# Attention steps with all three groups of scores in one run, and the turns of the probabilities behind them

### What is the reference?

```python
def _mla_forward(hidden_states, ...):          # H = 32 heads, NOPE 128, ROPE 64, VD 128
    q = _rmsnorm(hidden_states @ Wq_a, q_a_ln_w) @ Wq_b
    ...
    kv = _rmsnorm(compressed, kv_a_ln_w) @ Wkv_b
    ...
    q_pe = _apply_rope(q_pe, cos, sin)
    k_pe = _apply_rope(k_pe, cos, sin)
    ...
    scores = jnp.einsum('bhqd,bhkd->bhqk', qf, kf) * scale
    scores = jnp.where(causal, scores, jnp.finfo(scores.dtype).min)
    probs = jax.nn.softmax(scores, axis=-1)
    o = jnp.einsum('bhqk,bhkd->bhqd', probs, v)
    o = o.transpose(0, 2, 1, 3).reshape(b, s, H * VD)
    return o @ Wo
...
x = x + 0.5 * ffn(layernorm(x))
x = x + mla(layernorm(x))
x = x + 0.5 * ffn(layernorm(x))
```

### Which lines change?

On TensorE a step no longer alternates between scores and turns: the three groups of scores come in one run, then two groups of turns, the output product and the last turns. On ScalarE the exponentials of all three groups come behind the second copy of turns and ahead of the third. On VectorE the maxima of group 1 stay ahead of the sum of the output product in odd steps and go behind it in even ones. What is computed stays the same.

```diff
--- before.py
+++ after.py
@@ -1105,12 +1105,14 @@
                 value_weights(1)
                 scores(8, 2)
                 for u in STEPS:
-                    for n in range(3):
-                        if u < UNITS:
+                    if u < UNITS:
+                        for n in range(3):
                             scores(u, n)
-                        if n == 2 and out_of(u) is not None:
-                            out_product(out_of(u))
-                        turn_probs(u - 2, n)
+                    turn_probs(u - 2, 0)
+                    turn_probs(u - 2, 1)
+                    if out_of(u) is not None:
+                        out_product(out_of(u))
+                    turn_probs(u - 2, 2)
                     for work, i in fills(u):
                         if work in work_of:
                             work_of[work](i)
@@ -1436,14 +1438,11 @@
                 queries_hi(5, 1)
                 for u in STEPS:
                     probs_turned(u - 2, 0)
-                    if u < UNITS:
-                        exponentials(u, 0)
                     probs_turned(u - 2, 1)
                     if u < UNITS:
-                        exponentials(u, 1)
+                        for n in range(3):
+                            exponentials(u, n)
                     probs_turned(u - 2, 2)
-                    if u < UNITS:
-                        exponentials(u, 2)
                     if u % 2 == 0 and u // 2 + 1 < N_PB:
                         for h in range(2):
                             queries_hi(u // 2 + 1, h)
@@ -1889,14 +1888,15 @@
                 for u in STEPS:
                     if u < UNITS:
                         row_max(u, 0)
+                    if u < UNITS and u % 2 == 1:
                         row_max(u, 1)
                     if u in (UNITS - 3, UNITS - 1, UNITS):
                         normalize(u - 1)
-                    if u < UNITS and u % 2 == 1:
-                        row_max(u, 2)
                     if out_of(u) is not None:
                         add_out(out_of(u))
                     if u < UNITS and u % 2 == 0:
+                        row_max(u, 1)
+                    if u < UNITS:
                         row_max(u, 2)
                     if u < UNITS and u not in (UNITS - 3, UNITS - 1):
                         normalize(u - 1)
```

### What does the profiler show before the change?

One profiled execution on the slowest core, in us unless ns is written; L12 is line 12 of the kernel. 1 busy time (PEld: TensorE's weight loads), 2 busy tenths in 40 slices (PEclk: granted clock), 3 DMA queues, 4 the chain that ended last, 5 costly groups with the idle time before them and its releaser, 6 DMA issues.

```text
span 880.5 us, 13287 instructions
## 1 busy us (share of the span) xinstructions
PE 867.1 (98%) x4731; PEld 698.3 (79%) x4731; DVE 547.5 (62%) x1469; ACT 474.5 (54%) x1196; POOL 238.8 (27%) x286
## 2 busy tenths in 40 slices
PE   8999999999999999999999999999999999999998
PEld 7788888888876878787777778787877788888886
DVE  7877563444788777777777777777776821232222
ACT  4333222345689887878788878887876201010010
POOL 3002132140325443544344434534340130000000
PEclk9999999999999999999999999999999999999999
DMA  9984411100201011101110111010016910000001
GB/s 318 353 352 188 170 31 51 57 1 0 75 8 58 33 50 48 49 1 50 49 48 1 48 49 48 18 33 28 28 65 257 420 48 0 1 35 15 1 0 48
DMA packets 17938, 69.00 MB, mean 78 GB/s; under 512 B 2128, under 2 KB 4336, under 8 KB 15056
## 3 DMA queue, kind: packets, MB, share of 16 engines
q1 hardware_dynamic: 17360, 67.08, 20.6%
q10 hardware_dynamic: 512, 1.07, 0.4%
HBM read 48.74 MB, written 19.40 MB: 77 GB/s over the span
## 4 chain that ended last, share of the span: by engine, by line
PE 91%; DVE 5%; ACT 1%; issue 1%; DMA 1%; POOL 0%; SPq 0%; ACTq 0%; POOLq 0%
PE bank L683 26%; PE bank L696 13%; PE bank L916 13%; PE bank L988 9%; PE bank L961 8%; PE bank L940 7%; PE bank L851 2%; PE bank L871 2%; PE bank L873 2%; PE bank L872 2%; PE bank L875 2%; PE bank L874 2%; PE bank L750 1%; PE bank L840 1%; DVE PR L1733 1%; DVE stat L1475 1%
## 5 line engine op out<-in xcount | busy, mean ns | idle before, releaser
L683 PE MATMUL bank<-XT,W 128*128 128x512 f32 x1040 | 247.4, 391 | 1.1 <-ACT XT L1137 0.8
L683 PEld LDWEIGHTS bank<-XT,W 128*128 128x128 f32 x1040 | 193.6, 188 | 41.8 <-issue 1.0
L1302 ACT ACTIVATE PR<-PR,low 128x512 f32<-128x512 f32 (+3 forms) x256 | 143.2, 561 | 52.7 <-DVE low L1733 51.9
L562 POOL TENSOR_TENSOR QF<-QF,SB 64x512 f32<-64x512 f32 x64 | 82.2, 1284 | 222.5 <-DVE SB L1717 220.0
L1733 DVE CUSTOM_DVE_ANT_0 PR<-bank,mask 128x512 f32<-128x512 f32 (+3 forms) x256 | 114.8, 484 | 17.1 <-PE bank L916 16.5
L1172 ACT ACTIVATE S<-bank 128x512 f32<-128x512 f32 x40 | 23.9, 598 | 168.1 <-PE bank L683 168.1
L696 PE MATMUL bank<-W,HH 128*128 128x512 f32 x352 | 109.6, 392 | 1.4 <-issue 1.4
L1558 DVE TENSOR_TENSOR H<-bank,S 128x512 f32<-128x512 f32 x40 | 27.6, 689 | 131.9 <-PE bank L683 131.7
L1313 ACT COPY PT<-bank 128x512 f32<-128x512 f32 (+1 forms) x192 | 96.5, 506 | 23.5 <-PE bank L940 22.7
L940 PE MATMUL bank<-ident,PR 128*128 128x128 f32 x640 | 102.0, 275 | 1.3 <-DVE PR L1744 1.3
L988 PE MATMUL bank<-WVO,OT 128*128 128x512 f32 x384 | 98.6, 394 | 0.0
(11 more groups left out here) (153 smaller groups left out, 1242.7 us busy)
## 6 DMA issues: line engine op xcount, KB each, us to landing
w_scratch<-W SPq DMA_DIRECT2D x11, 1536.0 KB, 7.2
W<-w_scratch SPq DMA_DIRECT2D x11, 1536.0 KB, 10.2
PV<-in_pair_v SPq DMA_DIRECT2D x16, 576.0 KB, 3.8
WF<-in_ffn_w SPq DMA_DIRECT2D x10, 768.0 KB, 13.8
PQ<-in_pair_q SPq DMA_DIRECT2D x16, 448.0 KB, 4.5
WF<-in_lora_j SPq DMA_DIRECT2D x10, 144.0 KB, 12.5
xres<-in_x SPq DMA_DIRECT2D x4, 256.0 KB, 5.4
xres<-in_x SPq DMA_DIRECT2D x1, 1024.0 KB, 15.4
```

What stands on the lines that cost most here:

```text
L562: nc.gpsimd.tensor_tensor(QF[r, h, :], QF[r, h, :], SB2[r, :], ALU.add).then_inc(s_qadd, 1)
L683: mm = pe.matmul(b[:], W[slot(j, n)][:, 2 * i + w, k * P:(k + 1) * P], XT[:, x, k, :], start=((k, w, x) == order[0]), stop=((k, w, x) == o ...
L1302: nc.scalar.activation(PR[u % 4][:, i:i + N], PR[u % 4][:, i:i + N], ACT.Exp, bias=low[:, u % 4, q:q + 1], scale=-1.0, accum_out=sums[:, u ...
```

### How long did it take before?

| what | value |
|---|---|
| median of 3 runs | 882.72 us (882.49 to 882.85) |
| the profiled execution, its own time | 882.26 us |
| its span in the profile | 880.5 us, granted TensorE clock 1.0 |
| TensorE matmuls, busy | 867.1 us (98%) |
| TensorE weight loads, busy | 698.3 us (79%) |
| VectorE, busy | 547.5 us (62%) |
| ScalarE, busy | 474.5 us (54%) |
| GpSimd, busy | 238.8 us (27%) |
| chain of work that ended last | TensorE 91%, VectorE 5%, ScalarE 1% |

### What did the forecast say?

The prediction took TensorE to bound the attention steps. Its terms, -0.08 and +0.09 us a step, came to about nothing over 55 steps, with no new wait; it forecast 882.2 us, range 879.8 to 885.8 us.

### What happened to the run time?

The kernel needs nearly the same time, 0.32% more.

The changed kernel takes 885.55 us (median of 8 runs, 885.31 to 885.76) against 882.73 us before in the same comparison: a ratio of 1.0032, interval 1.0022 to 1.0043. It is slower by 2.8 us, where 882.2 us and "the same" as the likeliest case had been forecast.

The account below looks back on a forecast made before the run.

Parts of the forecast that it names:

- "the same": Whole kernel: time neither faster nor slower than before, given a chance of 0.41, against 0.33 for faster and 0.26 for slower.
- TensorE bounds the steps: Attention steps, 400 to 670 us: TensorE busy for all 270.00 us, against VectorE's 202.10 and ScalarE's 217.45 us of work.
- merging two runs removes one start behind transposes: TensorE's scores in a step: one start behind transposes fewer, a gain of 0.08 us.
- a run of eight transposes costs 0.09 us more than two of four: TensorE's turns in a step: eight transposes in one run take 0.79 us, 0.09 more than twice 0.35.
- the two cancel: TensorE's passes in each step: -0.08 + 0.09 us comes to about nothing.
- the 0.03 us of error allowed: TensorE's net per step: perhaps 0.03 us of error either way, 1.6 us over 55 steps.
- I find no wait that reaches TensorE: Attention steps: exponentials and query roundings move about 1 us later, first turns some 1.2 us later, without making TensorE wait.
- The rival that was put at 888 us: Attention steps: later maxima push exponentials, copies, swaps and rotations past TensorE's step, 0.1 us each; slower had chance 0.26.

### Why was the prediction wrong: the last steps are shorter than the ones it looked at?

The change puts the three groups of scores of an attention step in one run on TensorE, moves ScalarE's third copy of turns behind the exponentials, and defers a row maximum of VectorE in even steps. It made the kernel slower by 2.8 us (885.55 against 882.73 us, ratio 1.0032, 1.0022 to 1.0043). **The main cause is two waits of TensorE in the last steps of the attention: step 62 became 0.8 us longer and what follows 1.5 us. With only the last six steps (60 to 65) put back in the old order, and all the others left changed, the kernel took 883.36 us, ratio 1.0007 (0.9998 to 1.0016): 2.2 us of the 2.8 come back.** The rest is about 1 us that TensorE needs more for its own order, less 0.4 us gained in the first steps.

- "TensorE bounds the steps" was right for the steady ones. With the old order it was busy for all of the 270 us from 400 to 670 us, with the new one for 269.48 us, of which the missing 0.52 us is the wait in step 62. A steady step changed by 0.02 us, where its mean length was 7.11 us.

- That merging two runs removes one start behind transposes, worth 0.08 us, that a run of eight transposes costs 0.09 us more than two of four, and that the two cancel, came out near the truth with wrong terms. The scores of an even step fell from 2.01 to 1.90 us, as both later groups now follow scores. Eight transposes rose from 0.74 to 0.79 us only, since the second run of four had taken 0.39 us and not 0.35. But the output product now starts behind transposes and rose from 1.39 to 1.47 us; I had counted the net of starts and not looked at that product. The sum is +0.02 us a step, within the 0.03 us of error allowed; that it came so near is luck, as its errors offset each other. Over 49 steps it was 1.0 us, between 0.99 and 1.01 us in each of the five kernels that had TensorE's new order in all of those steps. With the old order on TensorE and the new ones on the others, the same 49 steps cost 0.25 us. The forecast of 882.2 us lies 0.5 us below the kernel before, and no term of the sum gave that gain.

- What such a start may be can be read at the weight loads. Timelines of the loads, first of the kernel before (a start of scores behind transposes, then the output product behind scores), then of the changed kernel (the output product behind transposes):

```profile
507.01 0.30 PEld L916 LDWEIGHTS bank<-KTa,QH 128*128 128x128 f32 x2
...
508.64 1.23 PEld L988 LDWEIGHTS bank<-WVO,OT 128*128 128x128 f32 x6
```

```profile
508.90 1.23 PEld L988 LDWEIGHTS bank<-WVO,OT 128*128 128x128 f32 x6
```

  The matmuls of these loads start at 507.03, 508.75 and 508.93 us: the load of the output product led its matmul by 0.11 us behind scores and leads by 0.03 behind transposes. So the product lost the head start of its load, and that agrees in size with the 0.08 us; no run changed the head start alone, so this cause is not shown. The Trainium skill, "TensorE: Matmul & The Clock Gate", section "Step-by-step: what each phase is for", says that a next tile's weights load while the current matmul runs. By that rule, the trace agrees behind scores, where 0.11 us is led, and shows next to none of it behind transposes, with 0.02 and 0.03 us.

- "I find no wait that reaches TensorE" is the step that failed. It was argued from rows of one steady even step of 8.46 us and never from the last ones. Steps 61 and 63 have no queries, and step 64 has no scores: before the change, step 61 took 4.39 us (657.32 to 661.71) and step 62 6.84 us. VectorE does not become shorter by as much: it was busy for 3.88 us of step 61, 88%, against 75% from 400 to 670 us, while ScalarE stayed at 78% against 81%. The slack that the steady steps leave to a later maximum is gone there, and what the runs showed in place of no wait are two waits that make 2.3 us.

- The first wait, 0.5 us idle at the last scores of step 62, comes from VectorE's deferral in step 60. It made the exponentials, the copy, the roundings and the maxima of step 61 late one after the other; in the last 5.04 us ahead of the wait VectorE was busy for 5.00. With that one pair of maxima put back in step 60 (and the copy below), step 62 was 0.78 us shorter than in the changed kernel, where the copy alone had made it 0.02 us shorter, and the kernel took 883.97 us (1.4 us over the kernel before in its comparison; 1.8 us with the copy alone put back).

- The second, 1.2 us idle at the second turns of step 64, is for ScalarE's third copy of step 63, which now stands behind the last exponentials. Before the change this copy ended at 673.60 us and the turns that need it began at 673.65 us, so there was no slack for a later copy. With only that copy put ahead of the last exponentials the kernel took 884.63 us, 0.9 less, and a wait of 0.29 us stayed. TensorE's merged scores have a part of their own in it: with only TensorE's order changed the kernel took 884.40 us (ratio 1.0018, 1.0009 to 1.0027) and waited 0.52 us at that place, since the first turns and so the first copies come behind all three groups of scores. VectorE has a part as well. From step 63 on the traces lose 0.63 us with TensorE's order alone, 1.13 us with ScalarE's added to it, and 1.51 us with all three. In the other direction, with only ScalarE's and VectorE's orders changed, it took 885.42 us, no better than the whole change. The two halves do not add up, 1.6 and 2.6 us alone and 2.8 us together. By the traces the sum of the two is 1.6 us above the whole: 0.6 us of it because both make the same turns of step 64 wait, 0.4 us in step 62, 0.2 us in the steady steps and 0.3 us in the first ones.

- The rival that was put at 888 us, the chain of exponentials and copies running past TensorE in every step at 0.1 us each, named the right chain and the wrong place. In steps 13 to 61 the changed kernel's trace has no wait of TensorE; in the last ones it has two. The measured time lies inside the stated range, which ended at 885.8 us, by the width of that range and not by any term of the sum.

- The gain I had not seen is at the entry. Before, TensorE waited 1.13 us in step 9 and 0.20 us in step 11 for normalized probabilities; now the first turns come later, and in step 9 it waits 0.68 us for a maximum and 0.24 us for a copy instead, which leaves that step as long as it was (6.66 and 6.68 us), while step 11 has no wait and fell from 7.20 to 6.83 us. Steps 9 to 12 became 0.38 us shorter together, too little for what the end lost. With TensorE's order alone there was no gain (0.04 us longer), with ScalarE's added to it 0.42 us.

What stays open: the shares of the second wait hold for the order in which they are added, and in another order they come out otherwise, since ScalarE's and VectorE's orders cost the full 1.51 us there without TensorE's. No run changes VectorE's order alone or ScalarE's alone, so whether the deferred maxima would make the first wait with ScalarE's old order is not shown.

### What carries over to other kernels?

A new order inside a software pipeline has to be followed through its entry and its last steps as well as through a steady one: steps that lose their filler work are where an engine that is not the bound elsewhere turns up as the bound, as VectorE did here, busy for 75% of the steady steps and 88% of a short one. There the loop body may need an order of its own. When the order of runs on TensorE changes, list for each run what stands ahead of it before and after, the unchanged ones too: the cost of following transposes moved here from two small groups to the largest one. And when a median moves by less than half a per cent, line up the starts of the same step in both traces; one table separates a loss in every step from a loss in two places, which busy shares could not (TensorE at 98% in both).

### What did the runs show that was not expected?

The cost of starting behind transposes is not fixed: it was 0.10 us for two scores of 384 columns (0.44 against 0.34 us), 0.02 us for two of 256 columns (0.31 against 0.29 us) and 0.08 us for the output product's six matmuls. So what the new order saved at the scores it lost at the product almost in full. An engine's lateness also passes through others and comes back: 0.7 us of maxima deferred in step 60 went through 10 us of ScalarE's and VectorE's work (654.70 to 664.65 us) before TensorE waited for it.
